# Rounding and clipping of the FFN weight tiles moved within the attention slot

### What is the reference?

```python
def weight_quant_fake(w):
    scale = 1.0 / jnp.clip(jnp.mean(jnp.abs(w)), EPS, None)
    return jnp.clip(jnp.round(w * scale), -1.0, 1.0) / scale
...
k = k / jnp.maximum(jnp.linalg.norm(k, axis=-1, keepdims=True), EPS)
k_bar = k.mean(axis=-1)
gamma = jax.nn.sigmoid(W_gamma * k_bar + b_gamma)
lam = jax.nn.sigmoid(W_lambda * k_bar + b_lambda)
rho = (1.0 - lam) * gamma
...
S = r * S + (1.0 - r) * jnp.einsum('bhv,bhk->bhvk', v_t, k_t)   # per token
y_t = jnp.einsum('bhv,bhvk->bhk', q_t, S)
...
x = x + _layernorm(attention(_layernorm(x)))
x = x + _layernorm(ffn(_layernorm(x)))      # w1: 4096 x 1024, w2: 1024 x 4096
```

### What was edited?

In slots 14 to 29, with n the slot's first tile number, ScalarE rounds tiles n-1, n and n+1 in mid-slot (after the second half of the decays, ahead of the unloading of the keys) and n+2 at the slot's end. VectorE clips n-2 and n-1 in mid-slot (after the state is shrunk, ahead of the unloading of the transposed input) and n and n+1 at the end, there after the gates' row (`gate_lr`), where before one tile stood ahead of that row and three behind it. The clipped value is written back into the f32 staging tile in place of a bf16 tile of its own, and the shrunk state in place, which adds a wait for the state's cast. The memory goes to a sixth staging tile. The DMA queue stores the clipped tiles after the residual's store and after the spreads of the decays, and TensorE does the first query and value projection of a slot ahead of the gates' product.

```diff
-    wst = [sb1("wst%d" % i, [128, 1024], F32) for i in range(5)]
+    wst = [sb1("wst%d" % i, [128, 1024], F32) for i in range(6)]
-    wmk = sb1("wmk", [128, 1024], BF16)
-    Sm = sb1("Sm", [128, 512], F32)
...
-    quant_at = {c: list(range(4 * (c - 14), 4 * (c - 13))) for c in range(14, 30)}
+    Q0, Q1 = 14, 29
+    round_mid, round_end, clip_mid, clip_end = {}, {}, {}, {}
+    for c in range(Q0, Q1 + 1):
+        n = 4 * (c - Q0)
+        round_mid[c] = list(range(max(0, n - 1), n + 2))
+        round_end[c] = [n + 2] if c < Q1 else [n + 2, n + 3]
+        clip_mid[c] = list(range(max(0, n - 2), n))
+        clip_end[c] = [n, n + 1] if c < Q1 else list(range(n, n + 4))
...                                              (DMA queue)
         def put_tile(n):
             q.wait_ge(fw_q, n + 1)
             q.dma_start(fw_dst(n), wqo[n % 4][:]).then_inc(wqo_st[n % 4], 16)
-            if n + 5 < 64:
-                load_fw(64 + n + 5)
+            if n + 6 < 64:
+                load_fw(64 + n + 6)
...
             for n in sum_at.get(c - 1, []):
                 next_tile(n)
-            for n in quant_at.get(c - 1, []):
-                put_tile(n)
...
                 q.dma_start(x2_d[(c - 1) * CH:c * CH, :], xres[(c - 1) % 2][:]
                             ).then_inc(x2_st[(c - 1) % 2], 16)
+            for n in clip_end.get(c - 1, []):
+                put_tile(n)
             if c + 2 < NTT:
                 spread_p(c + 2)
+            for n in clip_mid.get(c, []):
+                put_tile(n)
...                                              (TensorE)
             scores(c, 0)
+            if p + 1 < NP:
+                qv_proj(p + 1, 4 * i)
+                qn += 1
             if i == 0 and p + 1 < NP:
                 gates(p + 1)
             if p + 1 < NP:
-                qv_proj(p + 1, 4 * i)
-                qn += 1
                 qv_proj(p + 1, 4 * i + 1)
...                                              (VectorE)
             e.wait_ge(p_in[c % 2], 32 * (c // 2 + 1))
+            e.wait_ge(sbf_done, c)
             L.settle()
             L.done(e.tensor_tensor(
-                Sm[:].rearrange("p (a j) -> p a j", j=DK), Sf[:].rearrange("p (a j) -> p a j", j=DK),
+                Sf[:].rearrange("p (a j) -> p a j", j=DK), Sf[:].rearrange("p (a j) -> p a j", j=DK),
...
-            step(e.tensor_scalar(wmk[:], wst[k % 5][:], -BIGM, 1.0, ALU.add, ALU.min))
+            step(e.tensor_scalar(wst[k % 6][:], wst[k % 6][:], -BIGM, 1.0, ALU.add, ALU.min))
...
-            L.done(e.tensor_scalar(wqo[n % 4][:], wmk[:], -1.0, None, ALU.max, saturate=False), fw_q)
+            L.done(e.tensor_scalar(wqo[n % 4][:], wst[k % 6][:], -1.0, None, ALU.max, saturate=False), fw_q)
...
                 shrink_state(c)
+            for n in clip_mid.get(c, []):
+                quant_tile(n)
...
-            for n in quant_at.get(c, [])[:1]:
-                quant_tile(n)
             if nextgate:
                 gate_lr(p + 2)
-            for n in quant_at.get(c, [])[1:]:
+            for n in clip_end.get(c, []):
                 quant_tile(n)
...                                              (ScalarE)
             if c + 1 < NTT:
                 decay(c + 1, 1)
+            if c == Q0:
+                e.wait_ge(th_ready, 1)
+            for n in round_mid.get(c, []):
+                round_tile(n)
             if c + 4 < NTT:
                 unload_k(c + 4)
...
-            if c == 14:
-                e.wait_ge(th_ready, 1)
-            weights(0, 1)
+            for n in sums[:1]:
+                sum_tile(n)
             if i == 1 and c + 4 < NTT:
                 gate_rho(p + 2)
-            weights(1, 9)
+            for n in sums[1:]:
+                sum_tile(n)
+            for n in round_end.get(c, []):
+                round_tile(n)
```

More of the change, by code:

```diff
@@ L194, in build_program @@
     wst_in = [sem("wst_in%d" % i) for i in range(6)]
-    fw_in = [sem("fw_in%d" % i) for i in range(5)]
+    fw_in = [sem("fw_in%d" % i) for i in range(6)]
     wqo_st = [sem("wqo_st%d" % i) for i in range(4)]
@@ L379, in load_fw @@
         def load_fw(k):
-            q.dma_start(wst[k % 5][:], fw_src(k % 64)).then_inc(fw_in[k % 5], 16)
+            q.dma_start(wst[k % 6][:], fw_src(k % 64)).then_inc(fw_in[k % 6], 16)
         def next_tile(n):
@@ L387, in next_tile @@
                 q.wait_ge(fw_abs_s, n - n // 4)
-            load_fw(n + 5)
+            load_fw(n + 6)
         def put_tile(n):
@@ L443, in sync_program @@
             if c == 0:
-                for k in range(5):
+                for k in range(6):
                     load_fw(k)
@@ L939, in add_state @@
             else:
-                e.wait_ge(sbf_done, c)
                 L.settle()
-                L.done(e.tensor_tensor(Sf[:], Sm[:], DS[:], ALU.add), sf_done)
+                L.done(e.tensor_tensor(Sf[:], Sf[:], DS[:], ALU.add), sf_done)
         def sum_tile(n):
-            e.wait_ge(fw_in[n % 5], 16 * (n // 5 + 1))
-            L.done(e.tensor_reduce(absacc[:, n:n + 1], wst[n % 5][:], AX.X, ALU.add,
+            e.wait_ge(fw_in[n % 6], 16 * (n // 6 + 1))
+            L.done(e.tensor_reduce(absacc[:, n:n + 1], wst[n % 6][:], AX.X, ALU.add,
                                    apply_absolute_value=True), fw_abs_v)
@@ L1203, in sum_tile @@
         def sum_tile(n):
-            e.wait_ge(fw_in[n % 5], 16 * (n // 5 + 1))
-            w = wst[n % 5][:]
+            e.wait_ge(fw_in[n % 6], 16 * (n // 6 + 1))
+            w = wst[n % 6][:]
             L.done(e.activation(w, w, AF.Abs, accum_out=absacc[:, n:n + 1]), fw_abs_s)
@@ L1209, in round_tile @@
             k = 64 + n
-            e.wait_ge(fw_in[k % 5], 16 * (k // 5 + 1))
-            w = wst[k % 5][:]
+            e.wait_ge(fw_in[k % 6], 16 * (k // 6 + 1))
+            w = wst[k % 6][:]
             L.done(e.activation(w, w, AF.Identity, bias=bigm[:],
@@ L1300, in scalar_program @@
             last = p + 1 >= NP
[L1301 to L1309, removed]
+            sums = [n for n in sum_at.get(c, []) if not summed_by_vector(n)]
             if c < NTT and i == 0:
```

### What did one profiled run look like?

How to read it: one execution, slowest core, us unless ns; L and a number is a source line. 1 busy time by engine, 2 the same in 40 slices (tenths; PEclk the granted TensorE clock), 3 DMA queues, 4 the chain that set the end, 5 groups by cost and what they waited for, 6 DMA issues and landing times.

```text
span 1981.8 us, 33501 instructions; the slowest of 8 cores (1963.1 to 1981.8 us)
## 1 busy us (share of the span) xinstructions
PE 1666.1 (84%) x11058; PEld 917.3 (46%) x11058; DVE 1396.8 (70%) x2250; ACT 1030.1 (52%) x1812; POOL 154.5 (8%) x201
## 2 busy tenths in 40 slices
PE   0469988986776777665699999999999999999997
PEld 0145655654444444442344454444445444444543
DVE  3357877877677676753587877778787777878774
ACT  2266777876565656651345444454544445454442
POOL 0001111111101011110000000000000000000000
PEclk9789999988888888877799999999999999999998
DMA  7357888885575565669201011010101101010100
GB/s 231 111 181 229 278 284 287 276 278 189 186 235 183 179 215 183 206 162 243 90 22 43 25 40 43 22 43 23 43 22 43 43 23 43 22 44 22 43 22 22
DMA packets 76345, 241.90 MB, mean 122 GB/s; under 512 B 8720, under 2 KB 26256, under 8 KB 71696
## 3 DMA queue, kind: packets, MB, share of 16 engines
q1 hardware_dynamic: 75456, 236.09, 36.5%
q0 software_dynamic: 720, 3.67, 1.4%
HBM read 200.93 MB, written 42.47 MB: 123 GB/s over the span
## 4 chain that ended last, share of the span: by engine, by line
PE 60%; DVE 15%; issue 7%; ACT 7%; DMA 6%; SPq 3%; POOL 1%; DVEq 1%; ACTq 0%; POOLq 0%
PE F L764 22%; PE F1a L746 11%; PE F1b L746 11%; PE KO L573 6%; DVE s_wmk L953 2%; DMA s_E<-lts 2%; DVE s_wqo L957 2%; PE TPb L728 2%; PE TPa L728 2%; SPq L462 2%; PE QBa L588 2%; ACT s_E L1250 2%; ACT s_wst L1212 1%; PE F1a L750 1%; PE F1b L750 1%
## 5 line engine op out<-in xcount | busy, mean ns | idle before, releaser
L764 PE MATMUL F<-s_w2r,s_qhfm 128*128 128x512 fp8e4 x2048 | 464.6, 380 | 0.5 <-ACT s_qhfm L1354 0.5
L764 PEld LDWEIGHTS F<-s_w2r,s_qhfm 128*128 128x128 bf16 x2048 | 195.5, 98 | 214.2 <-issue 3.5
L746 PE MATMUL F1a<-s_w1r,s_qxfm 128*128 128x512 fp8e4 x1024 | 245.5, 383 | 3.1 <-ACT s_qxfm L1354 3.1
L746 PE MATMUL F1b<-s_w1r,s_qxfm 128*128 128x512 fp8e4 x1024 | 241.9, 379 | 0.0
L1250 ACT ACTIVATE s_E<-s_E,s_ebias 128x128 f32<-128x128 f32 x512 | 156.0, 389 | 73.1 <-POOL s_E L502 73.0
L1364 ACT ACTIVATE s_gel<-F1a,s_c1col 128x1024 f16<-128x1024 f32 x64 | 71.0, 1110 | 198.2 <-PE F1a L750 198.2
L573 PE MATMUL KO<-s_wk,s_xnT 128*128 128x512 bf16 x512 | 150.5, 460 | 26.9 <-DVE s_xres L826 14.4
L746 PEld LDWEIGHTS F1a<-s_w1r,s_qxfm 128*128 128x128 bf16 x1024 | 100.8, 99 | 126.5 <-issue 8.1
L746 PEld LDWEIGHTS F1b<-s_w1r,s_qxfm 128*128 128x128 bf16 x1024 | 98.9, 98 | 113.5
L673 PE MATMUL KO<-s_wo,s_Yfm 128*128 128x512 bf16 x512 | 125.7, 402 | 26.3 <-DVE s_ksm L853 22.9
L961 DVE TENSOR_REDUCE s_sm<-s_gel 128x1 f32<-128x4096 f16 x32 | 141.4, 4420 | 3.8 <-DVE s_gel L1020 0.5
(11 more groups left out here) (172 smaller groups left out, 2755.9 us busy)
## 6 DMA issues: line engine op xcount, KB each, us to landing
s_E<-lts SPq DMA_DIRECT2D x32, 1024.0 KB, 7.9
s_wst<-w1T SPq DMA_DIRECT2D x64, 512.0 KB, 7.3
s_wst<-w2T SPq DMA_DIRECT2D x64, 512.0 KB, 6.4
s_xin<-x SPq DMA_DIRECT2D x32, 512.0 KB, 8.7
s_Pb<-pts SPq DMA_DIRECT2D x64, 256.0 KB, 7.9
s_xres<-x SPq DMA_DIRECT2D x32, 512.0 KB, 9.3
x2s<-s_xres SPq DMA_DIRECT2D x32, 512.0 KB, 8.4
s_xq<-x2s SPq DMA_DIRECT2D x32, 512.0 KB, 4.2
```

What stands on the lines that cost most here:

```text
L746: i = e.matmul(F1[n % 2][:, half * 512:(half + 1) * 512], qxfm[c % 2][:, kc * 128:(kc + 1) * 128], w1r[:, lo:lo + 512], start=(kc == 0), s ...
L764: i = e.matmul(F2[:, eh * 512:(eh + 1) * 512], qhfm[:, kc * 128:(kc + 1) * 128], w2r[:, kc * D + eh * 512:kc * D + (eh + 1) * 512], start= ...
```

### How fast was the old version?

| | |
|---|---|
| time, median of 3 runs | 1978.34 us (1977.15 to 1985.39) |
| the profiled execution: its time, its span on the slowest core | 1983.51 us, 1981.8 us |
| PE, DVE, ACT busy over the span | 84%, 70%, 52% |
| 500 to 850 us, mean of PE / DVE / ACT busy in the seven stretches of 50 us | 35.9 / 34.7 / 30.1 us |
| 1000 to 1900 us (FFN), PE / DVE / ACT busy | 900 / 701.8 / 419.7 us |
| granted TensorE clock, 500 to 850 us | 0.81 to 0.87 of full |
| 60 roundings, then clips, lie between | 440 and 860 us |

### What was expected?

The prediction took a ring through VectorE, with no engine full, to bound slots 14 to 29. Savings of 3.4 us a slot, up to 54 us, were lowered to 2.5, 40 us: 1938 us, 80% range 1916 to 1966.

### Faster or slower?

The edit saved 2.8% of the run time.

With the change the kernel takes 0.9724 of the time before, 95% interval 0.9683 to 0.9765: it took 1924.58 and 1927.82 us, against 1977.15 to 1985.39 us before. The profiled execution had a span of 1922.9 us, 58.9 us less than before.

The account below looks back on a forecast made before the run.

Parts of the forecast that it names:

- the chain which sets a slot's length runs through VectorE: Slots 14 to 29: no engine is full; a ring of moments, residual, key projection, reductions and output projection sets the length.
- most of its idle time ahead of the clips goes: Slot's end: VectorE's 63.7 us idle ahead of first clips, 4.2 us in each of 15 slots, nearly all goes.
- An even slot was to save about 4.0 us: Even slots of 14 to 29: about 4.0 us saved, roundings free while ScalarE stood idle 6.03 us.
- The early roundings were to hold the keys back by some 3 us in odd slots: Odd slots, mid-slot: roundings on ScalarE, behind the decays, delay the square of the keys by some 3 us.
- the shorter end to take that up: Odd slots: the slot's end, shorter by two tiles, makes up for the some 3 us delay of the key square.
- An odd slot was to save 2.8 us: Odd slots of 14 to 29: about 2.8 us saved, the gates' row still waiting for ScalarE.
- I take 2.5 a slot: Slots 14 to 29: saving lowered to 2.5 us a slot, 40 us in all.
- the 3.4 that the timeline gave: Slots 14 to 29: 3.4 us saved a slot, from about 4.0 us in even and 2.8 us in odd slots.
- a later output projection: One reason for the lowered saving: in mid-slot, the output projection starts later than 683.17; no size of its own.
- The 54 us of the sum: Slots 14 to 29: 3.4 us a slot makes up to 54 us in 16 slots.
- The gates' place on TensorE and the sixth staging tile bring little: TensorE's order and the added staging memory: both left at zero in the forecast.
- The strongest way to the other side: Mid-slot clips and roundings delay reductions and state, 1 us a slot net loss, 1995 us; slower was given 0.06.

### Why was the prediction right, and where it was off?

The prediction, 1938 us (1916 to 1966) and faster with 0.87, held in its direction, its range and its mechanism. Measured were 1925 to 1928 us, 0.9724 of before.

**The main cause, as measured.** VectorE sets the length of slots 14 to 29: it is busy 312 us there in the kernel before and in the changed one, and its idle time fell from 136.4 to 71.7 us while these slots together fell from 448.1 to 384.0. Two moves did it, with about equal weight. Rounding three of a slot's four tiles in mid-slot, alone, brought 1.74% (0.9826 of the time before): it removed the clips' wait for ScalarE (67.7 to 4.0 us) but made the reductions of the keys wait longer for ScalarE to unload them (5.2 to 28.8 us). Clipping two of the four tiles in mid-slot, alone, brought 2.00% (0.9800): it filled the 22.0 and 5.2 us that VectorE had waited there for TensorE's transposes and for the keys. Both together, and nothing else of the change, brought 3.59% (0.9641), about their sum and more than the whole change.

**Point by point.**

- That the chain which sets a slot's length runs through VectorE, and that most of its idle time ahead of the clips goes: right. It went from 63.7 to 13.4 us. But the prediction took the 63.7 us for waits of each slot's first clip, 4.2 us a slot. In the trace most even slots waited 2.7 us, most odd ones 3.3 us and then 1.63 us more for a second rounding, and the last two slots 8.1 us each.
- An even slot was to save about 4.0 us: right, one in the middle of the stretch went from 26.27 to 22.24 us. Its waits for transposes, keys and rounding had been 1.00, 0.25 and 2.69 us, and none is left; the three early roundings lie in idle time of ScalarE.
- The early roundings were to hold the keys back by some 3 us in odd slots, and the shorter end to take that up: right that they do (3.3 us in the odd slot behind that one), but it is the two clips in mid-slot that take up most of it. With the roundings moved alone VectorE waits 28.8 us for the keys in all, and 9.4 us when two clips stand ahead of the reductions and run in that time.
- An odd slot was to save 2.8 us, "since the gates' row still waits for ScalarE". It saved 3.6 us (32.05 to 28.41). The row does wait, 13.5 us in seven slots, but the wait of 1.63 us for a second rounding went with the first and was left out of the sum.
- "I take 2.5 a slot", down from the 3.4 that the timeline gave, was the weakest step: for the first and last slots, tiles that come late, and a later output projection. Measured were 4.0 us a slot. From pair to pair of slots the saving was 7.3, 10.9, 7.5, 7.6, 7.2, 7.8, 6.9 and 9.0 us: the first pair is like the rest, and the last, which had waited 8.1 us for a rounding in each of its slots, gains more. No rounding waited for a load. The output projection did start later, TensorE waiting 23.7 us for the reductions in eleven slots, and it hardly mattered: VectorE came to its result late enough to wait only 2.0 us for it in all.
- The 54 us of the sum without that discount come close to the 55 us that 0.9724 makes of 1978 us, and this is partly luck: slots 14 to 29 saved 64.1 us, and slot 31, which the sum left out, gave 5.4 of them back.
- "The gates' place on TensorE and the sixth staging tile bring little": so it is for the gates' product, since with TensorE's order put back the time stayed as it was (0.9726). No run changed the number of staging tiles alone, but the two moves did better without the sixth. What was not weighed costs time. With one clip put back ahead of the gates' row on VectorE, slots 14 to 29 took 375.6 us in place of 384.0. And the change stores the clipped tiles at a later place in the DMA queue: the last four land 26.8 to 30.7 us after issue in place of 1.7, and slot 31 is longer, by 5.4 us on the slowest core and 2.9 us on average.
- The strongest way to the other side, that clips and roundings in mid-slot delay more than the end gives back, 1995 us, did not come. Its true part is seen with the roundings moved alone: 23.6 us of new waiting for the keys against 63.7 us of waiting that went.

By the Trainium skill, VectorE: DVE Perf Modes, section "The perf-mode tier table", a `tensor_scalar` on f32 in SBUF runs at two elements a cycle; by that rule the clip through the f32 tile should cost what the clip that reads f32 cost already. The trace agrees: the two instructions take 706 and 694 ns, where the one that read f32 took 694. The one that read the bf16 tile had taken 694 ns too, so giving that tile up lost nothing.

### What carries over to other kernels?

When one engine sets the length of a stage, its work does not have to change for the stage to get shorter: add up its idle time by what ends it, and lay work that is free to move into the gaps, ahead of instructions that wait for others anyway. Moving the producer earlier and moving the consumer into a gap are two separate gains: here each brought about half by itself, and together they brought the sum. But look where the moved work pushes the delay: the early roundings made the keys late, and the clips in mid-slot then ran in that time. Where an instruction's input comes last, as that of the gates' row did once the roundings were early, put free work ahead of it and not behind. And at the end of a stage look at what the last small stores queue up with, for the next stage's loads may wait for them.

### What did the runs show of the hardware?

VectorE's small instructions on 128x64 elements take some 0.2 us, but 1.8 to 2.0 us when GpSimd's `affine_select` (2.00 us) starts just ahead of them. From the timelines, in the kernel before:

```profile
653.72 0.22 DVE L868 TENSOR_TENSOR s_zg<-s_kbar,s_w2x 128x64 f32<-128x64 f32 x1
653.99 2.00 POOL L502 TENSOR_SCALAR_AFFINE_SELECT s_E<-s_E 128x2048 f32<-128x2048 f32 x1
654.04 2.02 DVE L873 TENSOR_TENSOR s_zg<-s_zg,s_b2g 128x64 f32<-128x64 f32 x1
```

And after, where the same select meets the next instruction of the row:

```profile
678.26 0.22 DVE L882 TENSOR_TENSOR s_zg<-s_zg,s_b2g 128x64 f32<-128x64 f32 x1
678.34 2.00 POOL L510 TENSOR_SCALAR_AFFINE_SELECT s_E<-s_E 128x2048 f32<-128x2048 f32 x1
678.59 1.81 DVE L884 TENSOR_SCALAR s_zg<-s_zg 128x64 f32<-128x64 f32 x1
```

Each time VectorE's instruction ends with GpSimd's, so VectorE stands still for some 1.7 us; in both kernels that happened in five of the eight odd slots from 14 to 29, and the profile counts it as busy. The Trainium skill, SBUF — State Buffer, section "SBUF: two separate sides", says that GpSimd and VectorE share a pair of ports under an exclusive lock, which an instruction of VectorE needs in a two-port mode or with two inputs in SBUF, and that whichever starts first keeps it for its whole instruction while the other is blocked. The trace agrees: the instruction at 678.26, which had started before the select, kept its 0.22 us.

While slots 14 to 29 got shorter, the granted clock of TensorE rose from 0.84 to 0.89 of full (0.92 with the two moves alone): it was at the full level of 2.4 GHz for more of the time. The engine was busy for 71% of the stretch before (317.9 of 448.1 us) and 81% after (310.2 of 384.0). The higher clock is not what shortened the slots. TensorE's busy time fell by 7.7 us, the slots by 64.1. And the even slot compared above was granted less clock after the change than before (0.85 against 0.91) and is 4.0 us shorter all the same.
